# A fifth tile of gathered tokens: tokens of an expert block gathered two blocks ahead

## What was changed

There are five token tiles and not four. The fifth lies on the space of two buffers that only the routing uses (rtmp and ohp), and is cleared with the fourth, after the routing has ended. In block b GpSimd gathers the tokens of block b + 2, where it gathered those of block b + 1; the places in the first layer (before the weights of chunks 2 and 4) stay as they were, and block 0 now has such gathers too. Tokens of blocks 0 and 1 are gathered ahead of the loop as before.

```diff
@@ -247,7 +247,10 @@
     k.be1g = lambda i: b1g[:, i * 32:(i + 1) * 32]
     rtm = fl(1028)
     k.rtmp = lambda lo, n: rtm[:, lo:lo + n]
-    k.ohp = bf(2048).rearrange("p (t c) -> p t c", c=128)
+    ohp = bf(2048)
+    k.ohp = ohp.rearrange("p (t c) -> p t c", c=128)
+    at4 = k.at - 4104
+    xg4 = arena[:, at4:at4 + 4104].bitcast(F32)
     k.oha = bf(16 * 66).rearrange("p (t c) -> p t c", c=66)
     xh = bf(2048)
     k.xh = lambda u: xh[:, u * 1024:(u + 1) * 1024]
@@ -257,7 +260,7 @@
     h1 = bf(8192)
     k.h1 = lambda f: h1[:, f * 256:(f + 1) * 256]
     xg3 = fl(2052)
-    k.x2g = lambda slot, u, lo=0, hi=1026: (xg3 if slot == 3 else xg)[:, (slot % 3 * 2 + u) * 1026 + lo:(slot % 3 * 2 + u) * 1026 + hi]
+    k.x2g = lambda slot, u, lo=0, hi=1026: (xg, xg3, xg4)[max(slot - 2, 0)][:, ((slot if slot < 3 else 0) * 2 + u) * 1026 + lo:((slot if slot < 3 else 0) * 2 + u) * 1026 + hi]
     assert k.at <= NA, k.at
     k.sem = namedtuple("Sems", SEMS)(*[st.enter_context(nc.semaphore(name)) for name in SEMS])
     return k
@@ -435,15 +438,17 @@
         gather_rows(nc, eng, k, dr, 1, u, last_token)
     gather_bias1(nc, eng, k, dr, 1, last_bias)
     g.memset(k.x2g(3, 0), 0.0)
-    g.memset(k.x2g(3, 1), 0.0).then_inc(k.sem.s_clr, 1)
+    g.memset(k.x2g(3, 1), 0.0)
+    g.memset(k.x2g(4, 0), 0.0)
+    g.memset(k.x2g(4, 1), 0.0).then_inc(k.sem.s_clr, 1)
     eng.wait_ge(k.sem.s_clr, 2)
     for b in range(NB):
         for c in range(8):
-            if b >= 1 and b + 1 < NB and c in (2, 4):
+            if b + 2 < NB and c in (2, 4):
                 eng.wait_ge(k.sem.s_h1, 32 * b + 4 * c + 2)
                 if b >= 3:
-                    eng.wait_ge(d_y(k, (b + 1) % 4), 32 * ((b - 3) // 4 + 1))
-                gather_rows(nc, eng, k, dr, b + 1, c // 2 - 1, last_token)
+                    eng.wait_ge(d_y(k, (b + 2) % 5), 32 * ((b - 3) // 5 + 1))
+                gather_rows(nc, eng, k, dr, b + 2, c // 2 - 1, last_token)
             if b == 0 and c == 2:
                 eng.wait_ge(k.sem.s_be2, 1)
                 gather_bias2(nc, eng, k, dr, 1, last_bias)
@@ -468,8 +473,8 @@
     eng.wait_ge(k.sem.s_y, 4 * NB)
     for u in range(2):
         scatter_rows(nc, eng, k, out_d, NB - 1, u, last_token)
-    for slot in range(4):
-        eng.wait_ge(d_y(k, slot), 32 * ((NB + 3 - slot) // 4))
+    for slot in range(5):
+        eng.wait_ge(d_y(k, slot), 32 * ((NB + 4 - slot) // 5))
 
 
 def sc_kind(k, kind, n):
@@ -527,9 +532,9 @@
 
 
 def gather_rows(nc, eng, k, dr, b, u, last_token):
-    nc.gpsimd.indirect_dma_start(out=k.x2g(b % 4, u), out_offset=None, in_=dr["x2d"][:],
+    nc.gpsimd.indirect_dma_start(out=k.x2g(b % 5, u), out_offset=None, in_=dr["x2d"][:],
                                  in_offset=rows_at(k.slot_u[:, 2 * b + u:2 * b + u + 1]),
-                                 bounds_check=last_token, oob_is_err=False).then_inc(d_xg(k, b % 4), 16)
+                                 bounds_check=last_token, oob_is_err=False).then_inc(d_xg(k, b % 5), 16)
 
 
 def gather_bias1(nc, eng, k, dr, b, last_bias):
...
```

More of the change, by code:

```diff
@@ L110, in d_xg @@
 def d_xg(k, slot):
-    return (k.sem.d_xg0, k.sem.d_xg1, k.sem.d_xg2, k.sem.d_xg3)[slot]
+    return (k.sem.d_xg0, k.sem.d_xg1, k.sem.d_xg2, k.sem.d_xg3, k.sem.d_xg4)[slot]
 def d_y(k, slot):
-    return (k.sem.d_y0, k.sem.d_y1, k.sem.d_y2, k.sem.d_y3)[slot]
+    return (k.sem.d_y0, k.sem.d_y1, k.sem.d_y2, k.sem.d_y3, k.sem.d_y4)[slot]
 def d_be1(k, i):
@@ L546, in scatter_rows @@
     nc.gpsimd.indirect_dma_start(out=out_d[:], out_offset=rows_at(k.slot_u[:, 2 * b + u:2 * b + u + 1]),
-                                 in_=k.x2g(b % 4, u, 0, 1024), in_offset=None,
-                                 bounds_check=last_token, oob_is_err=False).then_inc(d_y(k, b % 4), 16)
+                                 in_=k.x2g(b % 5, u, 0, 1024), in_offset=None,
+                                 bounds_check=last_token, oob_is_err=False).then_inc(d_y(k, b % 5), 16)
 def prog_tensor(nc, eng, k):
@@ L1085, in prog_vector @@
             for jh in range(2):
-                y = k.x2g(b % 4, u, jh * 512, jh * 512 + 512)
+                y = k.x2g(b % 5, u, jh * 512, jh * 512 + 512)
                 v.tensor_add(y, pk[4 + u * 2 + jh][:, 0:512], y).then_inc(k.sem.s_y, 1)
@@ L1465, in vector_tokens @@
     for u in range(2):
-        x = k.x2g(b % 4, u, 0, 1024)
+        x = k.x2g(b % 5, u, 0, 1024)
         op = v.tensor_add(x, x, k.be2g)
@@ L1700, in scalar_tokens @@
 def scalar_tokens(nc, eng, k, b):
-    eng.wait_ge(d_xg(k, b % 4), 32 * (b // 4 + 1))
+    eng.wait_ge(d_xg(k, b % 5), 32 * (b // 5 + 1))
     for u in range(2):
-        nc.scalar.activation(k.xh(u), k.x2g(b % 4, u, 0, 1024), AF.Identity, bias=k.x2g(b % 4, u, 1024, 1025),
-                             scale=k.x2g(b % 4, u, 1025, 1026)).then_inc(k.sem.s_xh, 1)
+        nc.scalar.activation(k.xh(u), k.x2g(b % 5, u, 0, 1024), AF.Identity, bias=k.x2g(b % 5, u, 1024, 1025),
+                             scale=k.x2g(b % 5, u, 1025, 1026)).then_inc(k.sem.s_xh, 1)
 def build_nc(T):
```

## The program it belongs to

```python
# x: (8, 2048, 1024) float32; one sequence per core
h = layernorm(x)
x = x + h + attention(h)                 # gated delta rule, 8 heads of 128
h = layernorm(x)
logits = h @ Wr + br                     # 4 experts
top_expert = argmax(logits, axis=-1)
mask = one_hot(top_expert, 4)
out = 0
for e in range(4):
    h1 = relu(h @ We1[e] + be1[e])       # 1024 -> 4096
    oe = h1 @ We2[e] + be2[e]            # 4096 -> 1024
    out = out + mask[..., e:e + 1] * oe
return x + out
```

## Where the time went without the edit

| what | us |
|---|---|
| median of the runs | 1261.64 |
| profiled execution, device time | 1265.53 |
| its span on the slowest core (core 2) | 1264.0 |
| spans of the eight cores | 1231.9 to 1264.0 |
| start of blocks 0 to 5 (core 2, chain) | 557.3, 616.6, 673.1, 729.6, 797.2, 853.6 |
| start of blocks 6 to 10 | 938.1, 994.9, 1080.3, 1136.7, 1193.2 |
| end of the matmuls of block 10 | 1248.8 |
| PE busy over the span | 998.1 (79%) |

### One profiled run, no edit

One profiled execution on the slowest core, in us unless ns is written; L12 is line 12 of the kernel. 1 busy time (PEld: TensorE's weight loads), 2 busy tenths in 40 slices (PEclk: granted clock), 3 DMA queues, 4 the chain that ended last, 5 costly groups with the idle time before them and its releaser, 6 DMA issues.

```text
span 1264.0 us, 22848 instructions; the slowest of 8 cores (1231.9 to 1264.0 us)
## 1 busy us (share of the span) xinstructions
PE 998.1 (79%) x8188; PEld 690.3 (55%) x8188; DVE 418.7 (33%) x933; ACT 483.3 (38%) x948; POOL 425.0 (34%) x484
## 2 busy tenths in 40 slices
PE   1535776778877888549999997999389983999995
PEld 0423554556555565437667583758157651858572
DVE  6566667777677565320101101010010101010100
ACT  2424755557666676124223140414023320415130
POOL 4160372237228341133334332343124330343300
PEclk9956888899999999659999998999789995999998
DMA  5649536345743863894016996699939996010000
GB/s 138 101 94 121 71 39 114 68 67 78 107 73 72 101 97 82 190 324 153 23 35 107 188 232 146 109 177 182 181 85 174 174 169 150 18 36 17 30 1 0
DMA packets 49804, 136.67 MB, mean 108 GB/s; under 512 B 23152, under 2 KB 24096, under 8 KB 41504
## 3 DMA queue, kind: packets, MB, share of 16 engines
q0 software_dynamic: 39616, 94.29, 45.2%
q1 hardware_dynamic: 9936, 40.39, 11.2%
q10 hardware_dynamic: 144, 0.53, 0.1%
HBM read 427.84 MB, written 36.72 MB: 368 GB/s over the span
## 4 chain that ended last, share of the span: by engine, by line
PE 64%; DVE 9%; DMA 7%; issue 6%; ACT 5%; another core or an unknown queue 3%; DVEq 2%; POOL 1%; ACTq 0%; POOLq 0%; SPq 0%
PE pq L936 23%; PE pq L952 21%; DMA arena<-x2d,slot_u 7%; PE pq L811 4%; PE pq L756 4%; DVE arena L1226 2%; PE pq L905 2%; PE pq L896 1%; DVE arena L1101 1%; PE pq L965 1%; ACT arena L1617 1%; PE pq L691 1%; PE pq L695 1%; ACT arena L1642 1%
## 5 line engine op out<-in xcount | busy, mean ns | idle before, releaser
L952 PE MATMUL pq<-arena 128*128 128x512 bf16 x1408 | 314.6, 383 | 0.9 <-DMA arena<-we2t,widx_u 0.9
L936 PE MATMUL pq<-arena 128*128 128x256 bf16 x2816 | 312.0, 274 | 0.9 <-DVE arena L1463 0.9
L1567 ACT ACTIVATE arena<-pq,arena 128x256 bf16<-128x256 f32 x352 | 166.6, 473 | 349.6 <-PE pq L936 347.0
L936 PEld LDWEIGHTS pq<-arena 128*128 128x128 bf16 x2816 | 276.9, 98 | 36.5 <-issue 1.2
L952 PEld LDWEIGHTS pq<-arena 128*128 128x128 bf16 x1408 | 138.2, 99 | 164.5 <-issue 9.0
L1463 DVE COPY arena<-pq 128x1024 bf16<-128x1024 bf16 x22 | 15.2, 692 | 511.8 <-PE pq L965 511.8
L457 POOL DMA_INDIRECT arena<-we2t,widx_u x80 | 79.6, 996 | 224.0 <-PE pq L952 217.3
L452 POOL DMA_INDIRECT arena<-we1t,widx_u x80 | 79.2, 990 | 174.4 <-PE pq L936 158.9
L491 POOL TENSOR_TENSOR arena<-arena 128x1024 bf16<-128x1024 bf16 x16 | 31.4, 1963 | 212.6 <-PE pq L744 204.2
L1703 ACT ACTIVATE arena<-arena 128x1024 bf16<-128x1024 f32 x22 | 26.0, 1231 | 152.0 <-DMA arena<-x2d,slot_u 152.0
L965 PE MATMUL pq<-sb_c_identb,arena 128*128 128x128 bf16 x176 | 15.4, 239 | 72.3 <-ACT arena L1703 71.2
(11 more groups left out here) (229 smaller groups left out, 1388.9 us busy)
## 6 DMA issues: line engine op xcount, KB each, us to landing
arena<-x SPq DMA_DIRECT2D x29, 512.0 KB, 5.1
w1b<-we1t POOLq DMA_DIRECT2D x16, 512.0 KB
w2b<-we2t POOLq DMA_DIRECT2D x16, 512.0 KB
arena<-w1b SPq DMA_DIRECT2D x8, 1024.0 KB, 25.4
arena<-w2b SPq DMA_DIRECT2D x8, 1024.0 KB, 15.5
x2d<-arena SPq DMA_DIRECT2D x15, 513.0 KB, 11.7
arena<-wwT POOLq DMA_DIRECT2D x1, 2048.0 KB, 19.1
arena<-woT POOLq DMA_DIRECT2D x1, 2048.0 KB, 19.1
```

The lines of the kernel that those rows point to most:

```text
L936: mm = nc.tensor.matmul(pk[i % 3][:, 0:256], k.w1(c)[:, kc, fi * 128:(fi + 1) * 128], k.xhT(b % 2)[:, kc, :], start=(kc == 0), stop=(kc == ...
L952: mm = nc.tensor.matmul(pk[4 + u * 2 + jh][:, 0:512], k.h1(c * 4 + fs)[:, u * 128:(u + 1) * 128], k.w2(c)[:, fs, jh * 512:(jh + 1) * 512], ...
L1567: s.activation(k.h1(f), k.pk[(b * 32 + f) % 3][:, 0:256], AF.Relu, bias=k.be1g(b % 2)[:, f:f + 1]).then_inc(k.sem.s_relu, 1)
```

## A guess before measuring

Token stops in blocks 3, 5 and 7 lay on the chain that sets the end; after the change the weight load itself limits. Gains of 11, 17 and 18 us make 46, less 7 is 39: 1223 us, between 1208 and 1243.

## Timing with the edit

The edit saved 3.3% of the run time.

The changed kernel takes 1217.03 us (median of 4 runs, 1216.45 to 1220.13), the kernel before in the same comparison 1260.67 us. The ratio is 0.967, with a 95% interval of 0.965 to 0.9691. That is 42.7 us more than the changed kernel takes, where 39 us were forecast.

The account below looks back on a forecast made before the run.

Parts of the forecast that it names:

- 39 us were forecast: Whole kernel: 46 us from blocks 3, 5 and 7, less 7 us, giving 1223 us.
- TensorE stopped for tokens: Second layer of blocks 3, 5 and 7: 60.0 us of token stops, gathers queued behind a new expert's last second-layer weights.
- the earlier gather: Token gathers: the same tokens asked for 56 us sooner, so the token stop should go.
- 17 and 18 us gained: Blocks 5 and 7: the last second-layer weights' landing still limits; 17 us of block 5's 28 gained, 18 us in block 7.
- all 11 us would come back in block 3: Block 3: last weights land at 775.5, before they are needed at 782, so its whole 11 us return.
- took off 7 us: Weight loads: closing idle DMA gaps on eight cores that share memory slows loads a little; 7 us off the gain.
- the sum: Gains of blocks 3, 5 and 7 together: 46 us, before 7 us is taken off.
- The strongest way to the other side: Weight loads: packed closer they stretch to 140 us, only block 3's gain stays, 1251 us; chance of within 2% 0.13.
- the blocks other than these three take 56.5 us: Expert stage: blocks 3, 5 and 7 take 67.6, 84.5 and 85.4 us, the others 56.5.

## Afterwards

### Why the prediction was right

- It said that in blocks 3, 5 and 7 TensorE stopped for tokens whose gathers stood behind the second-layer weights of a new expert on one DMA queue. That is the main cause of the outcome, and it is shown. With these weights left out, the kernel before ran in 1197.0 us, with no stop for tokens after the start of block 0, and the changed one in 1198.1 us (one run each): no difference is left for the change to win. With the weights in place, tokens gathered right behind the last of them gave 1261.6 us (0.996 of the kernel before), and right ahead of the first of them 1223.5 us (0.966). Behind the weights the tokens of block 6 were there 64.8 us after the start of block 5, as before the change (64.7 us), though they were asked for 7 and 13 us sooner; ahead of the weights they landed 57 us before the last of these weights. The Trainium skill says ("DMA: Bandwidth & Descriptors", "Two DMAs through the same engine are not ordered") that in one queue of one DMA engine the descriptors start in order but are pipelined. The trace agrees: in the kernel before, on core 3, the tokens came 2.8 us behind the last weights that were issued ahead of them.
- It took the earlier gather and not the fifth tile as the source of the gain. Five tiles with tokens one block ahead took 1268.5 us, 1.0015 of the kernel before. Four tiles with tokens two blocks ahead took 1221.8 us, 0.964 of it. The tile spares GpSimd a wait for a scatter, 16.25 us in block 5 and 16.74 us in block 7, which falls where its weight gathers move nothing.
- It said that the stop in blocks 5 and 7 would turn into a shorter one for the last second-layer weights, with 17 and 18 us gained, and that all 11 us would come back in block 3. Measured on the slowest core: 18.7, 18.1 and 11.1 us, and a new wait for second-layer weights of 17.4 us in all. Leaving these weights out of the changed kernel took its time to 1198.1 us, so they are the whole of the rest.
- It took off 7 us because loads packed closer on eight cores should slow one another. This step missed: the loads did not become longer. From the start of block 4 to the landing of the last second-layer weights it was 120.2 us before (917.4 - 797.2) and 118.3 us after (903.2 - 784.9); from the start of block 6 it was 120.9 and 118.4 us. Without the term the sum was 46 us, and on the slowest core in the two profiled executions the three blocks gave 47.9 us. The medians are only 42.7 us apart, for the profiled execution of the kernel before took 1265.53 us, 5.8 us more than its median (1259.7 us), and the one after 1216.8 us, close to its median. So the 7 us stood for nothing that happened, though with them the sum is no further from the 42.7 us than without them. One reason why the loads did not stretch may be that core 2 had no idle neighbour to lose: core 3's DMA engines were busy for a share of 0.93 to 1.02 in each window from 799 to 883 us before the change, and 1.01 to 1.04 after it. That was not tested.
- The strongest way to the other side was that loads stretch to 140 us, so that the stop stays nearly as long and only 11 us are won. They took 118 us, as above.
- It said that the blocks other than these three take 56.5 us. Block 0 took 59.4 us (58.8 after); the sum does not use it.
- The gain differs from core to core. The three stops had cost between 32.0 us (core 5) and 60.0 us (core 2). The spans ran from 1231.9 to 1264.0 us and run from 1197.0 to 1215.2 us now; in the changed kernel without the second-layer weights they lie within 4 us.

### What to carry to other kernels

Where small transfers that are needed soon share a queue with large ones, look at what stands ahead of them when they are issued, not only at how early they are issued: 7 to 13 us of lead behind the weights won nothing that the runs can tell from noise, a place ahead of them won about 43 us. When such a stop is taken away, the next one is the landing of the large transfer itself; its issue time and time to landing can be read in the trace of the kernel before, and the gain is the difference to that and not the whole wait. And a buffer that is added with a change of order is worth a test of its own, since the order alone may give all of it, as it did here (1221.8 us with four tiles).

### What the runs showed of the hardware that was not expected

The rate of a weight load went with what one certain other core did. Windows of the changed kernel, core 2 and then core 3 (us, busy time and count of each engine, then granted clock, DMA share, GB/s). Core 3 has loaded its second expert by 728 us, and loads its next one from 784 us on.

```profile
728.00:742.00 14.00, 14.00 (x128) 12.43 (x127) 2.48 (x4) 7.01 (x15) 4.95 (x6) 1.00 1.04 252
742.00:756.00 14.00, 14.00 (x131) 12.54 (x129) 0.00 (x0) 7.59 (x17) 4.94 (x5) 1.00 1.03 215
756.00:770.00 14.00, 14.00 (x68) 6.45 (x66) 0.00 (x0) 2.79 (x4) 6.05 (x6) 1.00 1.03 234
...
813.00:827.00 14.00, 14.00 (x73) 6.57 (x71) 0.00 (x0) 2.66 (x3) 6.05 (x6) 1.00 1.01 189
827.00:841.00 14.00, 14.00 (x74) 6.57 (x72) 3.65 (x4) 0.00 (x0) 5.77 (x6) 1.00 1.02 174
```

```profile
728.00:742.00 14.00, 14.00 (x131) 12.54 (x130) 0.00 (x0) 7.62 (x17) 5.96 (x7) 1.00 0.17 40
742.00:756.00 14.00, 14.00 (x109) 10.45 (x107) 0.00 (x0) 7.76 (x14) 4.01 (x5) 1.00 0.13 38
756.00:770.00 14.00, 14.00 (x79) 6.79 (x78) 1.10 (x2) 0.00 (x0) 5.80 (x7) 1.00 0.21 76
...
813.00:827.00 14.00, 14.00 (x78) 6.87 (x77) 1.63 (x3) 0.00 (x0) 5.80 (x6) 1.00 1.04 186
827.00:841.00 14.00, 14.00 (x89) 8.47 (x87) 4.50 (x6) 2.12 (x5) 5.87 (x7) 1.00 1.01 171
```

Core 2 moves 215 to 252 GB/s while core 3 moves 38 to 76, and 174 and 189 GB/s while core 3 loads too, with its DMA engines shown as fully busy (1.01 to 1.04) both times. At the same stage of a load the difference is as clear: in the first 42 us of block 3 core 2 moved 252, 215 and 234 GB/s, and in those of block 5, with core 3 loading, 176, 194 and 164. So a full DMA share doesn't tell that the core's own engines are the limit. The split between two loading cores is not even in every window: from 841 to 855 us core 3 moved 224 GB/s and core 2 176. In the same trace core 1 moves 219 to 239 GB/s from 813 to 855 us, with core 0 at 39 to 76, and 166 GB/s from 869 to 883 us, when core 0 loads too. The Trainium skill says ("HBM Reference", "Specifications (TRN2)") that the two cores of an HBM domain share its bandwidth; these rows agree, if cores 0 and 1, and 2 and 3, are such pairs. No run here held one core of a pair back to test it.

A stop of TensorE can cost more than its length, and a short one as much as a long one. Before, in the stop of block 5, the clock was granted at 0.67 from 896 to 910 us and at 0.50 (1.2 of 2.4 GHz) from 910 to 920 us. The 8 transposes behind the stop took 1.01 us in the chain, and the 16 matmuls behind those 4.46 us; elsewhere they take 0.45 and 3.45 us, so 1.6 us were lost after a stop of 26 us. After the change, with four stops of 1.1 to 2.9 us in that block, the clock was granted at 1.00 from 883 to 907 us, and each 16 matmuls took 3.61 us. But in block 7 a stop of 3.83 us was followed by 16 matmuls of 5.08 us, 1.6 us more than 3.45; and with the tokens gathered right ahead of the second-layer weights, on core 3, a stop of 2.27 us by 16 matmuls of 5.30 us. The clock in these two places was granted at 0.72. The windows, first in block 7 after the change, then with the gathers ahead of the weights:

```profile
1025.00:1031.00 6.00, 5.22 (x19) 2.21 (x20) 0.03 (x1) 0.00 (x0) 0.00 (x1) 0.72 0.62 176
```

```profile
893.00:899.00 6.00, 5.30 (x16) 1.96 (x17) 0.00 (x0) 0.00 (x0) 0.51 (x1) 0.72 0.99 199
```

Why one short stop costs this and another does not, these runs do not show.
